# K turned by two coefficient vectors along its columns, instead of by a transpose on TensorE

### What does this kernel compute?

```python
def _row_stochastic_causal(A, causal_mask):
    A = A * causal_mask
    return A / jnp.maximum(A.sum(axis=-1, keepdims=True), EPS)

z_l, z_g, v = h @ W_lang.T, h @ W_grav.T, h @ W_V.T          # per graph, shortened
zn = z_l / jnp.maximum(jnp.linalg.norm(z_l, axis=-1, keepdims=True), EPS)
A_l = jnp.maximum(jnp.einsum('bnd,bmd->bnm', zn, zn), 0.0) * not_eye
d2 = jnp.maximum(sq + jnp.swapaxes(sq, -1, -2) - 2.0 * jnp.einsum('bnd,bmd->bnm', z_g, z_g), 0.0)
A_g = jnp.exp(-d2 / (2.0 * sigma * sigma)) * not_eye
K = w_l * _row_stochastic_causal(A_l, adj) + (1.0 - w_l) * _row_stochastic_causal(A_g, adj)
x = _layernorm(x + jnp.einsum('bnm,bmd->bnd', K, v) @ W_O.T)
x = _layernorm(x + jnp.einsum('bnf,nm->bmf', x, adj * adj) + bias)
```

### What does the change do?

The scores of a graph are symmetric, and so is the exponential of its distances. K turned is therefore made on VectorE out of these scores and not by a transpose of K: the coefficients of K's rows (one for the language part, one for the gravity part) are turned on VectorE, written to DRAM and read back broadcast along the columns, and multiplied onto the scores; the mask is then that of the transposed adjacency, loaded once. This replaces `k_mix`, `k_full` and `turn_k` for all but the last graphs. `l_edges_by_row` becomes `links` (without mask) and `l_degree` (with mask and row sum). K v of graph m-2 moves behind the first projection on TensorE, `hu_low(m, 1)` and `kt_low` move to the next step on VectorE, and the orders on ScalarE and GpSimd are changed to go with it. The diff, cut:

```diff
...
+def build(nc, xt_d, x_d, adj_d, adjt_d, wlang_d, wgrav_d, wv_d, wot_d, gate_d, sigma_d, bias_d, out_d):
     B, N, D = x_d.shape
...
+        coef_dram = nc.dram_tensor("coef_scratch", [2, 2, P], F32, kind="Internal").ap()
...
+        def gauss_tile(g):
+            return adj if g < END and g % 2 else gauss
...
             for m in range(B + 4):
+                if 1 <= m < END:
+                    sp.wait_ge(coef_turn, m)
+                    sp.dma_start(coef_dram[(m - 1) % 2].rearrange("k (c n) -> c k n", c=C),
+                                 coef_turned[0:P:32, :, :]).then_inc(coef_out, 16)
                 if m < END:
                     sp.wait_ge(block_turned, m + 1)
                     sp.dma_start(norm_dram[m % 2], norm_turned[0:P:32, m % 2, :]).then_inc(norm_out, 16)
                 if m < END - C and m % C == C - 1:
                     load_chunk(m + 2 * C)
+                if 1 <= m < END:
+                    sp.wait_ge(coef_out, 16 * m)
+                    if m >= 2:
+                        sp.wait_ge(k_set, m - 1)
+                    sp.dma_start(coef_rows[:, :, :], coef_dram[(m - 1) % 2].rearrange("k n -> (k n)").partition_broadcast(P)).then_inc(coef_in, 16)
                 if m < END:
                     sp.wait_ge(norm_out, 16 * (m + 1))
-                    if m >= 2:
-                        sp.wait_ge(edges_l, m - 1)
-                    sp.dma_start(norm_cols[:, m % 2, :], norm_dram[m % 2].rearrange("c n -> (c n)").partition_broadcast(P)).then_inc(norm_in, 16)
+                    if m >= 1:
+                        sp.wait_ge(link_set, m)
+                    sp.dma_start(norm_cols[:, :], norm_dram[m % 2].rearrange("c n -> (c n)").partition_broadcast(P)).then_inc(norm_in, 16)
...
             def score(g):
                 if g % GROUP == 0:
                     pe.wait_ge(hu_lo[0], g + GROUP)
+                if 2 <= g < END:
+                    pe.wait_ge(link_set, g - 1)
+                    pe.wait_ge(gauss_exp, g - 1)
...
             for m in range(END):
+                score(m)
+                project_ahead(m, 0)
                 if m >= 2:
                     mix_values(m - 2)
-                score(m)
-                project_ahead(m, 0)
                 if m >= 3:
                     aggregate(m - 3)
                 project_ahead(m, 1)
                 turn_scores(m)
-                if m >= 1:
-                    turn_k(m - 1)
                 if m + 1 < END:
                     pe.wait_ge(v_lo, m + 1)
                     values(m + 1).then_inc(v_mm, 1)
...
             def kt_high(g):
-                act.wait_ge(kt_mm, g + 1)
+                if g < END - 1:
+                    act.wait_ge(k_set, g + 1)
+                    if g >= 2:
+                        act.wait_ge(kv_mm, g - 1)
+                    act.activation(kt[:, 0, g % 2, :], kmat[:, :], ACT.Copy).then_inc(kt_hi, 1)
+                    return
+                act.wait_ge(kt_mm, g - END + 2)
                 act.activation(kt[:, 0, g % 2, :], s_bank(g)[:, 0:P], ACT.Copy).then_inc(kt_hi, 1)
...
             for m in range(END):
                 p_copy(m)
-                if m >= 2:
-                    centred_high(m - 2)
-                v_high(m)
-                if m >= 2:
-                    square_1(m - 2)
-                hu_high(m, 0)
                 lower(m)
                 if m >= 4:
                     y_out(m - 4)
+                hu_high(m, 0)
+                v_high(m)
+                if m >= 2:
+                    centred_high(m - 2)
+                    square_1(m - 2)
                 hu_high(m, 1)
-                if m >= 1:
-                    kt_high(m - 1)
                 distance_exp(m)
                 if m >= 3:
                     square_2(m - 3)
                 split_next(m, 0)
                 split_next(m, 1)
+                if m >= 1 and m < END:
+                    kt_high(m - 1)
                 if 2 <= m < END - 1:
                     w1s_high(m - 2)
                 split_next(m, 2)
...
             def kt_low(g):
                 dve.wait_ge(kt_hi, g + 1)
-                rest(kt[:, 1, g % 2, :], s_bank(g)[:, 0:P], kt[:, 0, g % 2, :]).then_inc(kt_lo, 1)
+                if 2 <= g < END - 1:
+                    dve.wait_ge(kv_mm, g - 1)
+                rest(kt[:, 1, g % 2, :], kmat[:, :] if g < END - 1 else s_bank(g)[:, 0:P], kt[:, 0, g % 2, :]).then_inc(kt_lo, 1)
...
+            def links(g):
+                p = g % 2
+                dve.wait_ge(norm_in, 16 * (g + 1))
+                dve.wait_ge(turned, g + 1)
+                if g >= 2:
+                    dve.wait_ge(k_set, g - 1)
+                dve.scalar_tensor_tensor(edges[:, p, 0, :], s_bank(g)[:, 0:P], 0.0, norm_cols[:, :],
+                                         ALU.max, ALU.mult).then_inc(link_set, 1)
+
+            def l_degree(g):
+                p = g % 2
+                dve.wait_ge(link_set, g + 1)
+                dve.wait_ge(edges_g, g + 1)
+                dve.scalar_tensor_tensor(edges[:, p, 1, :], edges[:, p, 0, :], 0.0, mask[:, :],
+                                         ALU.max, ALU.mult, accum_out=degree[:, p, 0:1]).then_inc(edges_l, 1)
+
+            def turn_coef(g):
+                dve.wait_ge(coef_set, g + 1)
+                if g >= 1:
+                    dve.wait_ge(coef_out, 16 * g)
+                dve.transpose(coef_turned[:, 0, :], coef[:, g % 2, 0:1].broadcast_to([P, 32]))
+                dve.transpose(coef_turned[:, 1, :], coef[:, g % 2, 1:2].broadcast_to([P, 32])).then_inc(coef_turn, 1)
+
+            def k_turned(g):
+                p = g % 2
+                dve.wait_ge(coef_in, 16 * (g + 1))
+                if g >= 1:
+                    dve.wait_ge(k_set, g)
+                dve.scalar_tensor_tensor(kmix[:, :], gauss_tile(g)[:, :], 1.0, coef_rows[:, 1, :],
+                                         ALU.min, ALU.mult).then_inc(g_scaled, 1)
+                dve.wait_ge(edges_l, g + 1)
+                dve.scalar_tensor_tensor(edges[:, p, 0, :], edges[:, p, 0, :], inv_norm[:, p:p + 1], coef_rows[:, 0, :],
+                                         ALU.mult, ALU.mult).then_inc(l_scaled, 1)
+                dve.wait_ge(g_scaled, g + 1)
+                dve.wait_ge(l_scaled, g + 1)
+                dve.tensor_tensor(kmix[:, :], kmix[:, :], edges[:, p, 0, :], ALU.add).then_inc(mix_l, 1)
+                dve.wait_ge(mix_l, g + 1)
+                if g >= 1:
+                    dve.wait_ge(kt_hi, g)
+                    dve.wait_ge(kt_lo, g)
+                dve.tensor_tensor(kmat[:, :], kmix[:, :], mask_t[:, :], ALU.mult).then_inc(k_set, 1)
...
             for m in range(END):
-                if m >= 2:
-                    add_x(m - 2)
                 if m >= 1:
-                    l_edges_by_row(m - 1)
+                    hu_low(m - 1, 1)
+                    links(m - 1)
+                    l_degree(m - 1)
                 if m >= 3:
                     w1s_low(m - 3)
+                if m >= 2:
+                    kt_low(m - 2)
                 diagonals(m)
                 if m >= 1:
                     invert(m - 1)
+                    turn_coef(m - 1)
+                split_ht(m + C)
+                turn_norm(m)
+                if m >= 2:
+                    add_x(m - 2)
                 v_low(m)
-                if m >= 1:
-                    k_mix(m - 1)
-                    k_full(m - 1)
-                turn_norm(m)
-                split_ht(m + C)
-                if m >= 2:
-                    centred_low(m - 2)
                 if m >= 3:
                     add_bias(m - 3)
                 hu_low(m, 0)
+                if m >= 2:
+                    centred_low(m - 2)
                 if m >= 1:
-                    kt_low(m - 1)
-                hu_low(m, 1)
+                    k_turned(m - 1)
                 g_edges(m)
+
+            hu_low(END - 1, 1)
+            kt_low(END - 2)
...
```

More of the change, by code:

```diff
@@ L44 @@
 WARM_UP = 6
-def build(nc, xt_d, x_d, adj_d, wlang_d, wgrav_d, wv_d, wot_d, gate_d, sigma_d, bias_d, out_d):
+def build(nc, xt_d, x_d, adj_d, adjt_d, wlang_d, wgrav_d, wv_d, wot_d, gate_d, sigma_d, bias_d, out_d):
     B, N, D = x_d.shape
@@ L82, in build @@
         kt = sb("kt", [P, 2, 2, P], F32R)
-        w1 = sb("w1", [P, 2, P], F32R)
         w1s = sb("w1s", [P, 2, P], F32R)
@@ L99, in build @@
         norm_turned = sb("norm_turned", [P, 2, 32])
-        norm_cols = sb("norm_cols", [P, 2, P])
+        norm_cols = sb("norm_cols", [P, P])
+        coef_turned = sb("coef_turned", [P, 2, 32])
+        coef_rows = sb("coef_rows", [P, 2, P])
         half_sq = sb("half_sq", [P, 2])
@@ L123, in build @@
         mask = sb("mask", [P, P])
+        mask_t = sb("mask_t", [P, P])
         w1f = sb("w1f", [P, 2, P])
@@ L138, in build @@
         w_in = [sem(f"w_in{k}") for k in range(3)]
-        adj_in, small_in = sem("adj_in"), sem("small_in")
+        adj_in, adjt_in, small_in = sem("adj_in"), sem("adjt_in"), sem("small_in")
```

(47 more changed lines are left out.)

### What did one profiled run look like?

How to read it: one execution, slowest core, us unless ns; L and a number is a source line. 1 busy time by engine, 2 the same in 40 slices (tenths; PEclk the granted TensorE clock), 3 DMA queues, 4 the chain that set the end, 5 groups by cost and what they waited for, 6 DMA issues and landing times.

```text
span 1178.7 us, 21731 instructions
## 1 busy us (share of the span) xinstructions
PE 1167.7 (99%) x6062; PEld 993.4 (84%) x6062; DVE 899.5 (76%) x3112; ACT 850.0 (72%) x1954; POOL 504.5 (43%) x1559
## 2 busy tenths in 40 slices
PE   9999999999999999999999999999999999999997
PEld 8888888888888888888888888888888888888885
DVE  5477777777777777787777777777777787777786
ACT  5467777777777777777777777776776776776767
POOL 0334444444444444444444444434434444434446
PEclk9999999999999999999999999999999999999999
DMA  5213223223223223223223223223223223223222
GB/s 191 82 58 111 88 90 115 88 94 111 88 93 111 89 92 113 88 92 113 89 90 114 88 90 110 93 89 114 89 89 116 89 88 116 88 88 114 81 80 71
DMA packets 77000, 114.79 MB, mean 97 GB/s; under 512 B 9552, under 2 KB 25552, under 8 KB 76880
## 3 DMA queue, kind: packets, MB, share of 16 engines
q1 hardware_dynamic: 76880, 113.41, 29.1%
HBM read 79.76 MB, written 33.62 MB: 96 GB/s over the span
## 4 chain that ended last, share of the span: by engine, by line
PE 97%; DMA 1%; SPq 1%; DVE 0%; POOL 0%; issue 0%; ACT 0%; POOLq 0%
PE v_ps L402 29%; PE hu_ps L388 20%; PE s_ps L442 15%; PE hu_ps L392 12%; PE kv_ps L431 7%; PE l_ps L458 7%; PE s_ps L422 2%; PE s_ps L477 1%; DMA xt<-xt_dram 1%; PE s_ps L402 0%; PE hu_ps L442 0%; PE s_ps L376 0%; SPq L297 0%; POOL rstd L1178 0%; PE setup_ps L388 0%
## 5 line engine op out<-in xcount | busy, mean ns | idle before, releaser
L402 PE MATMUL v_ps<-vo_w,ht 128*128 128x512 f32 x1512 | 376.8, 398 | 0.0
L402 PEld LDWEIGHTS v_ps<-vo_w,ht 128*128 128x128 f32 x1512 | 274.6, 188 | 52.2
L388 PE MATMUL hu_ps<-ht,u_hi 128*128 128x512 f32 x1016 | 274.4, 392 | 0.0
L388 PEld LDWEIGHTS hu_ps<-ht,u_hi 128*128 128x128 f32 x1016 | 182.9, 189 | 31.4
L442 PEld LDWEIGHTS s_ps<-hu,ht 128*128 128x128 f32 x1500 | 196.3, 191 | 9.7
L442 PE MATMUL s_ps<-hu,ht 128*128 128x256 f32 x1500 | 199.5, 283 | 0.0
L392 PE MATMUL hu_ps<-ht,u_lo 128*128 128x512 f32 x635 | 186.4, 391 | 0.0
L933 DVE SCALAR_TENSOR_TENSOR work<-kv_ps,xn 128x512 f32<-128x512 f32 x124 | 85.8, 692 | 128.9 <-PE kv_ps L431 128.9
L776 DVE TENSOR_TENSOR hu<-hu_ps,hu 128x512 fp32r<-128x512 f32 x254 | 173.1, 682 | 3.1 <-ACT hu L602 3.1
L626 ACT ACTIVATE hu<-hu_ps 128x512 fp32r<-128x512 f32 x248 | 147.8, 596 | 3.2 <-PE hu_ps L392 3.1
L685 ACT ACTIVATE w1s<-w1f,rstd 128x128 fp32r<-128x128 f32 x125 | 50.3, 402 | 131.3 <-POOL rstd L1118 131.2
(11 more groups left out here) (233 smaller groups left out, 1984.6 us busy)
## 6 DMA issues: line engine op xcount, KB each, us to landing
xt<-xt_dram SPq DMA_DIRECT2D x128, 256.0 KB, 3.7
xn<-x_dram SPq DMA_DIRECT2D x128, 256.0 KB, 3.9
out_dram<-rows SPq DMA_DIRECT2D x128, 256.0 KB, 3.2
norm_cols<-norm_scratch SPq DMA_DIRECT2D x124, 64.0 KB, 2.9
norm_scratch<-norm_turned SPq DMA_DIRECT2D x124, 0.5 KB
xt<-w_lang_dram SPq DMA_DIRECT2D x4, 256.0 KB, 3.5
work<-w_grav_dram SPq DMA_DIRECT2D x1, 1024.0 KB, 7.9
xn<-w_v_dram SPq DMA_DIRECT2D x1, 1024.0 KB, 10.2
```

The source lines that it names most:

```text
L388: pe.matmul(ps[:, :], u_hi[:, kind, d, c, :], ht[:, 0, (m // C) % 2, d, :, :], start=(d == 0), stop=False)
L402: mm = pe.matmul(v_bank(m)[:, :], ht[:, a, (m // GROUP) % 2, c, m % GROUP, :], vo_w[:, b, c, :], start=(c == 0 and (a, b) == VALUE_PASSES[0]),
```

### What were the times without the change?

| What | Value |
|---|---|
| time, median of 3 runs (lowest to highest) | 1179.92 us (1179.33 to 1180.64) |
| profiled execution, its time and its span | 1180.6 us, 1178.7 us |
| busy, share of the span | PE 99%, PEld 84%, DVE 76%, ACT 72%, POOL 43% |
| granted TensorE clock, mean | 0.999 |
| chain that ended last | PE 97%, DMA 1%, SPq 1% |
| from 300 to 1000 us of the span: PE busy, DVE busy | 700.00 us, 543.80 us |

### What did the forecast say?

TensorE bounds the kernel at 8.86 us per graph; the saved transpose alone would give 1167 us, but a VectorE loop through DRAM of 9.1 to 9.2 us adds about 35 us over 122 steps: 1214 us, range 1167 to 1238.

### Did it help?

Change in run time: +7.1%.

The changed kernel takes 1262.84 us, median of 4 runs (1258.88 to 1269.0), against 1180.09 us (1179.33 to 1180.64) for the kernel before: a ratio of 1.0707, 95% interval 1.0686 to 1.0729. The forecast was 1214 us with a range up to 1238; the direction came true, the size did not.

A forecast was written before the change was run, and what follows sets the result against it.

The forecast's parts named there:

- Main cause: Coefficients' round trip through DRAM inside VectorE's ordered list becomes the bound: 9.1 to 9.2 us per graph against TensorE's 8.86.
- The transpose's worth: One transpose per graph off TensorE saves 0.10 us, not its modelled 0.27; 13 us over some 122 steps.
- VectorE's added work: Two more transposes and two more 128x128 operations bring VectorE from 6.9 to about 7.8 us per graph, which still fits.
- the length of the trip: Coefficients' transposes to landing of their broadcast read: 4.6 us together, from the norms' 1.6 to issue and 2.9 to landing.
- the work behind it: VectorE after the wait: nine 128x128 operations at about 0.29 us and one 128x512 at 0.6 to 0.7, 3.3 us.
- TensorE's waiting: TensorE waits some 0.4 us per graph for scores and high and low parts that come late.

### Why the direction was right and the size wrong

The change was forecast to cost time and it did: 1262.84 us against 1180.09. But 1214 us was predicted, with 1238 as the top of the range.

- **Main cause, right.** The forecast was a loop: the coefficients' way through DRAM (turn on VectorE, write, broadcast read) lies inside VectorE's ordered list, between this graph's coefficients and the multiplication by them, and the next graph's coefficients are made behind that multiplication. So it goes round once per graph, and its length replaces TensorE's 8.86 us as the step: 9.52 us on average. With the multiplication taking other data and not waiting for the read, and every operation and transfer kept, the kernel took 1196.68 us: 66 of the 83 us are this wait.
- **The transpose's worth, right.** It was put at 0.10 us per graph and not at its modelled 0.27 (times 122 that is 12 us, where the forecast has 13). With no wait for DRAM left in VectorE's list, TensorE's steps were 8.74 to 8.75 us in three of four, against 8.86 before.
- **VectorE's added work is not the cause, right.** 7.8 us per graph were forecast; 564.5 us of 700 at 9.52 us per graph are 7.7 us. That it fits is shown by the same 8.74 us steps, which hold all of it.
- **The step that failed: the length of the trip.** From the end of the coefficients' turn to the multiplication it was taken as 4.6 us, like the trip that the norms made through DRAM in the kernel before (1.6 to the read's issue, 2.9 to landing). On average it took 5.2 us: 2.0 to the read's issue and 3.2 from there to the multiplication. The forecast left out what stands ahead of the read in the queue, which issues its transfers strictly one after the other: the norms' write, which waits for GpSimd and VectorE, and in every fourth step an input load of 256 KB. The loop therefore went from the coefficients to the read by way of the norms, and not by the coefficients' own write, for which the queue waited in only 2 of 73 steps. In ordinary steps the trip was 4.9 us; in the fourth it was 5.9, as the load delayed the issue by 0.5 us and the read then landed in 3.53 us on average, up to 4.7. With the read issued ahead of the load it landed in 2.96 us in these steps.
- **Luck in the ordinary steps.** They took 9.16 us, as the forecast has it (9.1 to 9.2), because two errors cancel: the trip was 0.3 us longer and the work behind it 0.3 us shorter (3.0 us against 3.3, as its operations start before the one ahead has ended: the first at 604.05 for 0.29 us, the second at 604.26). The fourth steps took 10.38. By estimate, some 30 of these at 1.2 us more make 37 of the 49 us that are missing, and five stretches at TensorE's lower clock some 6. Of TensorE's waiting, forecast at 0.4 us per graph, there were 0.8 (9.52 less 8.75).
- **Not seen: a second loop in the same queue.** The norms' trip is in the list as well, and had slack before (VectorE waited 2.5 us for it in 700). With the coefficients' read moved first in the queue, the kernel took 1262.88 us, as long as without the move, because the norms came late instead. With that move and the low part of the second projection put ahead of the multiplication, VectorE hardly waited for the coefficients any more (0.5 us in 700) and waited 65.5 us for the norms: 1264.22 us. The low part's move alone gave 1224.49 us. With neither trip waited for, 1188.35 us.
- **Not seen: ScalarE's list.** Its new order puts the high part of K turned ahead of the last high parts of the next group's input. With the low part moved alone, that operation waited for VectorE, and TensorE's weight loads waited 30.0 us in 700 for those high parts. With neither trip waited for it did not wait in these steps, but ScalarE, busy without a pause, was still late, and TensorE lost 0.64 us at every fourth graph, some 20 us, which is more than the transpose gave back. So in this order the change was slower (1188.35 us against 1179.57) even with VectorE's waits for DRAM out of the way. This part was read from the trace and not undone by a run.

In the kernel before, the norms' write of 0.5 KB took 1.54 us from its issue to the issue of the read that waited for it; by the median, the norms' read of 64 KB landed in 2.9 us there and the coefficients' read of 128 KB in 3.0 in the changed kernel. The Trainium skill, "SBUF — State Buffer", section "The DMA setup-cost knee", says that a transfer pays about 2 us that don't scale with its bytes, mostly for its completion. That the size hardly counts agrees with the page; the 1.54 us are less than its figure, and the measurement decides.

### What carries over to other kernels?

A transfer whose result an engine needs in order to go on with the same ordered list is a loop: add up one turn of it, waits of the issuing queue included, and compare it with the step, before counting what the change saves on the busiest engine. Each entry between a write and its read in such an ordered queue belongs to that sum, with whatever it waits for itself, and a large load just ahead of the read lengthens its landing as well (3.53 us against 2.96 here). If several such trips share a queue, shorten them together: here, moving one ahead pushed the other back.

### What did the runs show of the hardware that was not expected?

GpSimd's 128x1 power for the norms, the same instruction in both kernels, took 567 ns before and 953 ns after, and it stands in the loop, ahead of the norms' write. The groups of GpSimd, 300 to 1000 us (count, busy us, mean ns, idle us), before:

```profile
L1089 POOL TENSOR_TENSOR inv_norm<-sq_floor,powers 128x1 f32<-128x1 f32 x79 | 44.8, 567 | 6.6
```

and after:

```profile
L1164 POOL TENSOR_TENSOR inv_norm<-sq_floor,powers 128x1 f32<-128x1 f32 x73 | 69.5, 953 | 6.1
L1213 POOL TENSOR_SCALAR floored<-degree,inv_norm 128x1 f32<-128x1 f32 x74 | 40.2, 544 | 45.6 <-DVE work L953 45.6
```

Before, it ran beside `v_low`, which has one operand in PSUM; after, it starts at 608.31, inside the 0.65 us of `split_ht` (from 608.18), whose two operands are in SBUF. The Trainium skill, "SBUF — State Buffer", section "Who interferes with whom", says that a VectorE instruction with two SBUF inputs contends with a GpSimd instruction that reads SBUF. The trace agrees, with 0.39 us more, and it holds the other case too: near the end of the same run the power ran beside an operation with one operand in PSUM (`l_ps`) and took 0.57 us again.

```profile
1227.92 0.69 DVE L894 SCALAR_TENSOR_TENSOR rows<-l_ps,bias 128x512 f32<-128x512 f32 x1
...
1228.08 0.57 POOL L1164 TENSOR_TENSOR inv_norm<-sq_floor,powers 128x1 f32<-128x1 f32 x1
```

The floor of the degree (L1213), which took 312 ns before, took 544 beside such operations. No run moved the power elsewhere in the steps, so its part of the loss isn't separated.

A write of 0.5 KB issued 0.36 us after a broadcast read of 128 KB in the same queue took 2.31 us until its reader could be issued (2.1 to 2.5 us in the 73 steps from 300 to 1000 us), against mostly some 1.55 us in the kernel before.
